# A 32-sequence language-model tower: the batch loop written out, and the decay rows sent to DRAM in one transfer

## The chip, the cores and the metric

The kernel runs on one core of a Trainium2 chip. Five engines work from their own instruction streams and meet at semaphores: TensorE (PE, whose weight loads are listed as PEld), VectorE (DVE), ScalarE (ACT), GpSimd (POOL) and SyncE (SP, which issues nearly all DMAs). The metric is the device time of one execution in microseconds (us), the median of several runs.

## The reference

The input is 32 sequences of 512 token ids. For each sequence:

```
ids  = hash of each token with the one before it          # 262143 buckets
h    = emb_weight[ids] @ proj.T * scale                   # 512 x 256
x    = layernorm(h)
q,k,v,og,i,f = x @ Wq,Wk,Wv,Wog,Wi,Wf                     # i,f: 15*tanh(./15), 8 heads
per token: m' = max(f+m, i); C = exp(f+m-m') C + exp(i-m') k v^T
           n = the same with k alone;  out = (q C) / max(|q n|, exp(-m'))
h    = h + (sigmoid(og) * layernorm(out)) @ Wout.T
h    = h + FFN(layernorm(h))      # sigmoid encoder, 64-wide code, 8 experts (top 2), sigmoid decoder, layernorm
```

All arithmetic is float32. The recurrence over tokens is computed in chunks of 64: inside a chunk as a masked product, between chunks as a carried state C. A query that reads the carried state is first multiplied by a decay, exp(m of the chunk's start minus the running maximum). These decays, one number per token and head, are the **decay rows** of this document.

## The kernel before

One sequence (512 tokens, in the code a batch `b`, of NB = 32) is one unit of work. It passes seven stages: `g` gathers the embedding rows, `h` projects and prepares gates, `c` does the recurrence, `t` the output projection and second layernorm, `f` the encoder and router, `x` the experts and decoder, `l` the last layernorm and the store. The stages are software-pipelined: in step b the gather of sequence b+3, `h` of b+2, `c` of b+1, `t` and `f` of b, `x` of b-1 and `l` of b-2 are interleaved. The table `ORDER` (L284 to L308) writes out by hand, for each engine, the order of the parts in a step; every engine executes its list in order. Semaphores count per sequence.

`run_all` (L317) runs the steps: -3 to 2 written out, then a hardware loop (`Fori`, 13 iterations) whose body holds two steps, an odd one (`i*2+3`) and an even one (`i*2+4`), so steps 3 to 28, and then steps 29 to 33 written out. In the loop the counts that are waited for are worked out in registers.

On PE a step begins with `x_exp0` (the expert product of sequence b-1, L1255 and L1256) and ends with `h_sg` (transposes, L1136). `c_int0` (L1176) is the first product of the carried state with the decayed queries `qd`; on PE's list it follows `x_exp7`.

The decay rows are exponentiated by ACT (`h_dec`, L593) into `dec[96:128]`, 32 rows (4 tiles of 128 tokens by 8 heads) of 128 tokens. Each row is needed on 16 partitions (the 16 query columns of its head), which a trip through DRAM does: `h_dw` (L362) writes the rows, each repeated 16 times, to `gdec`, in four DMAs of 128 pieces of 512 B; `c_dr` (L372) reads `gdec` into `decT`, 128 partitions of one 2 KB piece each. POOL's `c_qd` (L501) multiplies `decT` with the queries, and PE's `c_int0` needs the result. SP's list in a step is

```
c_gw0 c_gw1 c_dr l_store f_gs f_gates h_gd h_dw
```

`h_gd` (L360) writes the gate rows `G` to DRAM (`gd`), `c_gw0` and `c_gw1` (L393) read them back, spread over 64 partitions, into `W`; `c_gw0` waits until `gd` has landed, `c_gw1` until `c_gw0` has. So the two trips through DRAM that a sequence needs begin at the end of one step (`h_gd`, `h_dw`) and end at the beginning of the next (`c_gw0`, `c_gw1`, `c_dr`). POOL's list in the next step is `l_st c_mask0 c_mask1 c_bd1 c_qd c_mask2 ...`, where `c_mask0` (L494) needs `W`.

Of the kernel before, what the change touches and what calls it, by code (L numbers as in the profile page):

```python
# [20 lines left out]
F32 = mybir.dt.float32  # L21
# [6 lines left out]
P = 128  # L28
NB, S = 32, 512
NT = S // P  # L30
TILES = NB * NT
BUCKETS, EDIM, D = 262144, 128, 256
NH, DQK, DV = 8, 16, 32
# [4 lines left out]
NG = NT * NH  # L38
# [23 lines left out]
def bc1(ap, shape):  # L62

    return ap.unsqueeze(1).broadcast_to(shape)


def tower(nc, A, out):
    with ExitStack() as ctx:
        def sb(name, shape, dt=F32):
            return ctx.enter_context(nc.sbuf_tensor(name, shape, dt))  # L70

        def sem(name):
            return ctx.enter_context(nc.semaphore(name))

        def per(name, n):
            return PerBatch(sem(name), n)
# [88 lines left out]
        dec = sb("dec", [P, P])  # L165
        decT = sb("decT", [P, S])
# [46 lines left out]
        vareps4 = sb("vareps4", [P, NT])  # L213
        rs4 = sb("rs4", [P, NT])
        gd = nc.dram_tensor("gd", (2, NG, L), F32, kind="Internal").ap()
        gdec = nc.dram_tensor("gdec", (NH, DQK, NT, P), F32, kind="Internal").ap()
        gs = nc.dram_tensor("gs", (E, S), F32, kind="Internal").ap()

        X01 = ctx.enter_context(nc.psum_tensor("X01", [P, 2, 512], F32))
# [20 lines left out]
        st1, rs_ok, fi_ok, fiT_t, fi8_ok = per("st1", 3), per("rs_ok", 1), per("fi_ok", 2), per("fiT_t", 1), per("fi8_ok", 1)  # L240
        scan, dc_ok, exT_t, exs_ok = per("scan", 16), per("dc_ok", 1), per("exT_t", 1), per("exs_ok", 1)
        rsr_ok = per("rsr_ok", 1)
        carry_t, back_t, dec_ok, dw_in, dr_in, qd_ok = per("carry_t", 1), per("back_t", 1), per("dec_ok", 1), per("dw_in", 64), per("dr_in", 16), per("qd_ok", 1)
        qk_t, kT_ok, qT_ok, qbd_ok = per("qk_t", 2), per("kT_ok", 1), per("qT_ok", 1), per("qbd_ok", 4)
        vh_ok, wv_ok, sg_ok, sgT_t, sgT_ok = per("vh_ok", 1), per("wv_ok", 3), per("sg_ok", 1), per("sgT_t", 1), per("sgT_ok", 1)
        gd_in, gw_in, masked, dm_ok = per("gd_in", 16), per("gw_in", 64), per("masked", 4), per("dm_ok", 4)
# [63 lines left out]
        def run_step(name, parts, b, u, half):  # L310

            for part, *arg in ORDER[name]:
                n = AHEAD[part[0]]
                if not (isinstance(b, int) and not 0 <= b + n < NB):
                    parts[part](b + n, (u + n) % 2, half + (u + n) // 2, *arg)

        def run_all(name, eng, parts):  # L317


            for b in range(-3, 3):  # L320
                run_step(name, parts, b, b % 2, b // 2)
            with eng.Fori(0, (NB - 6) // 2) as i:
                run_step(name, parts, i * 2 + 3, 1, i + 1)
                run_step(name, parts, i * 2 + 4, 0, i + 2)
            for b in range(NB - 3, NB + 2):
                run_step(name, parts, b, b % 2, b // 2)

        NLOADS = 33
# [3 lines left out]
        def _(sp_):  # L332
# [29 lines left out]
            def h_dw(b, u, half):  # L362

                sp_.wait_ge(dec_ok.sem, dec_ok.at(b, 1))
                sp_.sem_inc(passed, 1)
                sp_.wait_ge(dr_in.sem, dr_in.at(b, 0))
                sp_.sem_inc(passed, 1)
                for p in range(NT):
                    rows = slice(96 + NH * p, 96 + NH * (p + 1))
                    sp_.dma_start(gdec[:, :, p, :], bc1(dec[rows], (NH, DQK, P))).then_inc(dw_in.sem, 16)  # L370

            def c_dr(b, u, half):  # L372

                sp_.wait_ge(dw_in.sem, dw_in.at(b, 64))
                sp_.sem_inc(passed, 1)
                sp_.wait_ge(qd_ok.sem, qd_ok.at(b, 0))
                sp_.sem_inc(passed, 1)
                sp_.dma_start(decT[:], gdec.rearrange("h d p t -> (h d) (p t)")).then_inc(dr_in.sem, 16)

            def c_gw(b, u, half, k):  # L380

# [28 lines left out]
            def l_store(b, u, half):  # L410
                sp_.wait_ge(out_ok.sem, out_ok.at(b, 1))
                dst = out[bass.ds(b * S, S), :].rearrange("(c p) d -> p c d", p=P)
                sp_.dma_start(dst, z[:]).then_inc(stored[u], 16)

            run_all("sync", sp_, {"h_gd": h_gd, "h_dw": h_dw, "c_dr": c_dr, "c_gw": c_gw, "f_gs": f_gs, "f_gates": f_gates, "l_store": l_store})
            for u in range(2):
                sp_.wait_ge(stored[u], 16 * NB // 2)
# [7 lines left out]
        def _(pool):  # L425
# [100 lines left out]
            def l_gain(b, u, half):  # L526
# [4 lines left out]

            pool.wait_ge(idx_ok, 1)
            run_all("pool", pool, {"g_rows": g_rows, "h_st": h_st, "h_vh": h_vh, "h_wv": h_wv, "c_mask": c_mask, "c_qd": c_qd, "c_bd": c_bd,
                                   "c_norm": c_norm, "t_st": t_st, "l_st": l_st, "l_gain": l_gain})

        @block.scalar
        def _(act):
# [116 lines left out]
            def x_dec(b, u, half, j):  # L654
                act.wait_ge(z_ok.sem, z_ok.at(b, j + 1))
                act.activation(z[:, 2 * j:2 * j + 2, :], z[:, 2 * j:2 * j + 2, :], ACT.Tanh,
                               scale=0.5).then_inc(tt_ok.sem, 1)

            run_all("act", act, {"h_eT": h_eT, "h_proj": h_proj, "h_gates": h_gates, "h_k": h_k, "h_og": h_og,
                                 "h_sg": h_sg, "h_dc": h_dc, "h_dec": h_dec, "h_ex": h_ex, "c_exp": c_exp, "c_num": c_num, "c_hoT": c_hoT,  # L660
                                 "t_xnT": t_xnT, "f_enc": f_enc, "f_route": f_route, "f_top": f_top, "h_qbd": h_qbd,
# [680 lines left out]
```

## Time and profile before

| | us |
|---|---|
| median of 3 runs | 2236.65 (2227.77 to 2243.83) |
| profiled execution, its own time | 2240.06 |
| span of the profile, first to last instruction | 2238.2 |
| mean granted TensorE clock | 0.962 |
| PE busy | 2069.5 (92%) |
| DVE busy | 1677.6 (75%) |
| POOL busy | 1043.8 (47%) |
| ACT busy | 961.8 (43%) |

The profiled execution is 1.4 us above the span (what lies around the first and last instruction) and 3.4 us above the median of the three timed runs. Engines run side by side, so the busy times are not to be added; what counts is the engine on whose list the work queues up, and what it waits for. A pipeline of equal steps is best read step by step: the boundaries used below are the starts of the last `h_sg` transpose of each step on PE.

### The profile page before, as it was taken

The numbers are of one execution on the slowest core, as the hardware profiler recorded it, in microseconds if no ns is written. First come the engines' busy times: TensorE is split into PE (matmuls) and PEld (weight loads), VectorE is DVE, ScalarE is ACT, GpSimd is POOL, SyncE is SP. The second block draws the span as 40 slices with busy tenths as digits, with TensorE's granted clock in tenths as the row PEclk, the third lists the DMA queues.
The fourth block names the chain that finished last, engine by engine and source line by source line (L and its number), as shares of the span: only waits on it lengthen the run. The fifth ranks groups of instructions, "written<-read, shape, count | busy, mean of one in ns | idle before, by whom it ended". The sixth has DMA issues, their size and how long they took to land.

```text
span 2238.2 us, 46633 instructions
## 1 busy us (share of the span) xinstructions
PE 2069.5 (92%) x14243; PEld 1386.4 (62%) x14243; DVE 1677.6 (75%) x4723; ACT 961.8 (43%) x2561; POOL 1043.8 (47%) x1166
## 2 busy tenths in 40 slices
PE   2678999999999999999999999999999999999986
PEld 2455666666666666666666666666666666666553
DVE  3346888788787778878777887878788787888754
ACT  0343444434444444444444444444444444444311
POOL 1444544545554454455535545544544555444412
PEclk8678999999999999999999999999999999999998
DMA  3112222112222211222221122222112222221111
GB/s 93 34 34 72 82 72 81 60 37 79 82 82 72 79 61 38 78 82 82 72 81 63 44 67 82 82 72 78 61 44 72 82 81 72 81 67 54 48 52 52
DMA packets 66524, 151.68 MB, mean 68 GB/s; under 512 B 12136, under 2 KB 46704, under 8 KB 62064
## 3 DMA queue, kind: packets, MB, share of 16 engines
q1 hardware_dynamic: 62192, 140.23, 19.8%
q0 software_dynamic: 4096, 8.40, 1.4%
q8 instruction: 137, 2.24, 0.4%
q14 instruction: 99, 0.81, 0.1%
HBM read 122.38 MB, written 26.21 MB: 66 GB/s over the span
## 4 chain that ended last, share of the span: by engine, by line
PE 74%; issue 7%; DVE 5%; POOL 4%; DMA 4%; ACT 3%; SPq 2%; POOLq 0%; DVEq 0%; ACTq 0%
PE Y L1283 9%; PE Y L1267 8%; PE X L269 6%; PE X L271 6%; PE X L270 6%; PE Y L1255 5%; PE X L1227 5%; PE Y L1256 4%; PE X L1186 4%; PE X L1203 4%; PE X L1176 3%; ACT hid L651 2%; PE X L1167 2%; PE X L1161 2%; POOL cbd L507 1%
## 5 line engine op out<-in xcount | busy, mean ns | idle before, releaser
L1008 DVE SCALAR_TENSOR_TENSOR hid<-Y,be1n,gb 128x512 f32<-128x512 f32 x512 | 368.5, 747 | 136.3 <-PE Y L1256 129.8
L608 ACT ACTIVATE W<-W,acol 128x64 f32<-128x64 f32 x1024 | 254.9, 334 | 291.6 <-POOL W L494 291.6
L460 POOL TENSOR_TENSOR rs<-vareps,mhalf 128x4 f32<-128x4 f32 x32 | 32.3, 1009 | 666.6 <-DVE vareps L766 666.6
L1267 PE MATMUL Y<-hid,we 128*64 128x512 f32 x1024 | 269.1, 613 | 2.3 <-DVE hid L1008 2.3
L1255 PE MATMUL Y<-conth,we 128*128 128x512 f32 x512 | 238.9, 467 | 34.1 <-issue 30.0
L1283 PE MATMUL Y<-decw,hid 128*128 128x256 f32 x1024 | 237.4, 385 | 4.9 <-ACT hid L651 1.5
L1283 PEld LDWEIGHTS Y<-decw,hid 128*128 128x128 f32 x1024 | 189.4, 190 | 37.7 <-ACT hid L651 13.8
L1256 PE MATMUL Y<-contl,we 128*128 128x512 f32 x512 | 206.5, 403 | 0.0
L507 POOL TENSOR_TENSOR cbd<-cst,blockmask 128x264 f32<-128x264 f32 x224 | 182.9, 837 | 36.5 <-PE X L1176 26.4
L1186 PEld LDWEIGHTS X<-vh,W 128*64 128x64 f32 x4096 | 153.5, 143 | 47.7 <-issue 28.5
L615 ACT ACTIVATE num<-X 128x264 f32<-128x264 f32 x128 | 49.6, 387 | 305.9 <-PE X L1186 305.9
L1255 PEld LDWEIGHTS Y<-conth,we 128*128 128x128 f32 x512 | 99.0, 193 | 126.1 <-issue 71.8
L494 POOL TENSOR_TENSOR W<-W,future 128x512 f32<-128x512 f32 x128 | 164.9, 1298 | 20.9 <-DMA W<-gd 20.9
L751 DVE COPY kg<-X 128x400 f32<-128x400 f32 x128 | 73.1, 571 | 125.8 <-PE X L271 125.8
L451 POOL DMA_INDIRECT e<-in_emb,idxs x128 | 133.5, 1043 | 58.4 <-issue 31.1
L1186 PE MATMUL X<-vh,W 128*64 128x33 f32 x4096 | 157.9, 226 | 0.0
L632 ACT ACTIVATE sp<-X,encb 128x512 f32<-128x512 f32 x128 | 88.3, 690 | 138.3 <-PE X L271 138.3
L473 POOL TENSOR_SCALAR vh<-v,rs,rsr 128x256 f32<-128x256 f32 x256 | 143.2, 571 | 7.2 <-POOL rsr L468 7.2
L1203 PE MATMUL X<-woutT,hoT 128*128 128x256 f32 x512 | 138.2, 417 | 0.0
L1203 PEld LDWEIGHTS X<-woutT,hoT 128*128 128x128 f32 x512 | 104.8, 210 | 42.8 <-issue 25.5
L524 POOL TENSOR_TENSOR rs<-vareps,mhalf 128x4 f32<-128x4 f32 x32 | 33.3, 1041 | 185.0 <-DVE vareps L1033 185.0
L847 DVE TENSOR_TENSOR W<-X,W 128x512 f32<-128x512 f32 x128 | 87.7, 685 | 41.9 <-ACT W L608 41.6
(239 smaller groups left out, 4650.5 us busy)
## 6 DMA issues: line engine op xcount, KB each, us to landing
gb<-gs SPq DMA_DIRECT2D x32, 2048.0 KB, 7.1
W<-gd SPq DMA_DIRECT2D x128, 256.0 KB, 3.9
out<-z SPq DMA_DIRECT2D x32, 512.0 KB, 3.0
gdec<-dec SPq DMA_DIRECT2D x128, 64.0 KB
decT<-gdec SPq DMA_DIRECT2D x32, 256.0 KB, 3.7
e<-in_emb,idxs POOLq DMA_INDIRECT x128, 2.6
W<-in_we SPq DMA_DIRECT2D x2, 512.0 KB
gb<-in_wall SPq DMA_DIRECT2D x1, 784.0 KB
```

What stands on the lines that cost most here:

```text
L269: mm(dst, wh, xh, start=start, stop=False)
L473: pool.tensor_scalar(vh[:, r, c, :, 0:DV], v[:, c, :].rearrange("p (h d) -> p h d", d=DV), rs[:, u, c:c + 1], rsr[:, r, c:c + 1], ALU.mult ...
L494: pool.tensor_tensor(r, r, bc1(future[:], (P, NH, L)), ALU.add).then_inc(masked.sem, 1)
L507: pool.tensor_tensor(cbd[:, slot(s)].rearrange("p (g n) -> p g n", n=HW), bc1(cst[:, s - 1], (P, 2, HW)), blockmask[:].rearrange("p h d -> ...
L608: ins = act.activation(W[:, c, h * L:(h + 1) * L], W[:, c, h * L:(h + 1) * L], ACT.Exp, bias=acol[:, c, h:h + 1], scale=-1.0)
L1008: dve.scalar_tensor_tensor(out=hid[:, ch % 4, :], in0=Y[ch % 2][:], scalar=be1n[:, ch:ch + 1], in1=gb[:, ch // 2, :], op0=ALU.max, op1=ALU ...
L1186: ins = mm(X[2][r * L:(r + 1) * L, h * DV1:(h + 1) * DV1], W[:, c, h * L:(h + 1) * L], vh[:, r, c, h, :], start=False, stop=h == NH - 1)
L1203: ins = mm(X[3 + j][:, c * D:(c + 1) * D], hoT[:, k, (2 * j + c) * P:(2 * j + c + 1) * P], woutT[:, k, :], start=k == 0, stop=k == 1)
L1255: mm(Y[ch % 2][:], w, conth[:], start=True, stop=False)
L1256: mm(Y[ch % 2][:], w, contl[:], start=False, stop=True).then_inc(w1_t.sem, 1)
L1267: mm(Y[2][x:x + M, :], we2[:, ch, :], hid[:, ch % 4, :], start=ch == 1, stop=j == NCH // 2 - 1).then_inc(w2_t.sem, 1)
L1283: ins = mm(Y[j][:, c * D:(c + 1) * D], hid[:, k, t:t + P], decw[:, k, :], start=k == 0, stop=k == 3)
```

## The change

`run_all` writes out all steps from -3 to 33; the loop is gone. The four DMAs of `h_dw` become one of 32 rows by 16 copies by 512 B, with `gdec` laid out as (tile and head, copy, token); `c_dr` therefore reads four pieces of 512 B for each partition where it read one of 2 KB. The semaphore of the write counts 16 for each sequence instead of 64. Nothing else differs.

```diff
-        gdec = nc.dram_tensor("gdec", (NH, DQK, NT, P), F32, kind="Internal").ap()
+        gdec = nc.dram_tensor("gdec", (NG, DQK, P), F32, kind="Internal").ap()
...
-            for b in range(-3, 3):
-                run_step(name, parts, b, b % 2, b // 2)
-            with eng.Fori(0, (NB - 6) // 2) as i:
-                run_step(name, parts, i * 2 + 3, 1, i + 1)
-                run_step(name, parts, i * 2 + 4, 0, i + 2)
-            for b in range(NB - 3, NB + 2):
+            for b in range(-3, NB + 2):
                 run_step(name, parts, b, b % 2, b // 2)
...
-                for p in range(NT):
-                    rows = slice(96 + NH * p, 96 + NH * (p + 1))
-                    sp_.dma_start(gdec[:, :, p, :], bc1(dec[rows], (NH, DQK, P))).then_inc(dw_in.sem, 16)
+                sp_.dma_start(gdec, bc1(dec[96:P], (NG, DQK, P))).then_inc(dw_in.sem, 16)
...
-                sp_.wait_ge(dw_in.sem, dw_in.at(b, 64))
+                sp_.wait_ge(dw_in.sem, dw_in.at(b, 16))
...
-                sp_.dma_start(decT[:], gdec.rearrange("h d p t -> (h d) (p t)")).then_inc(dr_in.sem, 16)
+                sp_.dma_start(decT[:].rearrange("p (c t) -> p c t", t=P), gdec.rearrange("(c h) d t -> (h d) c t", h=NH)).then_inc(dr_in.sem, 16)
```

## Rows read from the trace of the kernel before

**Rows 1.** The page: span; busy time, share of the span and instructions.
```profile
span 2238.2 us, 46633 instructions
PE 2069.5 (92%) x14243; PEld 1386.4 (62%) x14243; DVE 1677.6 (75%) x4723; ACT 961.8 (43%) x2561; POOL 1043.8 (47%) x1166
```

**Rows 2.** Busy time by stretch, the twelve odd steps 5 to 27; clock, DMA last.
```profile
444.66:512.99 68.33, 64.88 (x445) 44.01 (x444) 52.33 (x146) 29.92 (x81) 32.26 (x37) 0.95 0.22 68
...
1620.05:1684.61 64.56, 62.25 (x445) 42.11 (x444) 51.53 (x146) 29.98 (x81) 33.01 (x37) 1.00 0.23 71
...
sum 801.70, PE 768.62 PEld 518.52 DVE 621.88 ACT 359.71 POOL 388.32; mean PE 64.05 PEld 43.21 DVE 51.82 ACT 29.98 POOL 32.36
```

**Rows 3.** The same view, the thirteen even steps 4 to 28.
```profile
381.30:444.66 63.36, 62.40 (x445) 42.02 (x444) 52.53 (x146) 29.98 (x81) 32.81 (x37) 1.00 0.23 72
...
1557.11:1620.05 62.94, 62.31 (x446) 41.93 (x444) 52.55 (x146) 29.98 (x81) 32.84 (x37) 1.00 0.23 73
...
sum 824.78, PE 811.40 PEld 546.15 DVE 679.20 ACT 389.79 POOL 424.99; mean PE 62.42 PEld 42.01 DVE 52.25 ACT 29.98 POOL 32.69
```

**Rows 4.** The same view, steps 2, 3 (the loop's first) and 29.
```profile
254.35:317.72 63.37, 62.43 (x446) 42.03 (x445) 51.72 (x146) 29.95 (x81) 33.23 (x37) 1.00 0.24 72
317.72:381.30 63.58, 62.40 (x445) 42.14 (x444) 52.18 (x146) 29.82 (x81) 32.91 (x37) 1.00 0.23 72
2007.78:2071.55 63.77, 62.44 (x445) 41.85 (x444) 52.45 (x146) 30.14 (x81) 28.73 (x32) 1.00 0.21 67
```

**Rows 5.** Waits of PE: total us, times, longest.
```profile
PE Y L1255 <- issue: 30.0, 12, 3.7
```

**Rows 6.** PE in order of time (start, us) at the start of step 5.
```profile
448.15 0.76 PE L1255 MATMUL Y<-conth,we 128*128 128x512 f32 x1 [3.21 <-issue]
448.71 0.63 PE L1256 MATMUL Y<-contl,we 128*128 128x512 f32 x1
```

**Rows 7.** Busy time by stretch, step 5 after its first 2 us.
```profile
446.70:453.50 6.80, 5.35 (x13) 4.24 (x14) 3.27 (x11) 0.00 (x0) 0.90 (x2) 0.50 0.45 121
```

**Rows 8.** DMA queues, 444.6 to 448.2 us.
```profile
q8 instruction: 1, 0.02, 1.5%
```

**Rows 9.** SP in order of time, from step 3 into step 4.
```profile
378.12 0.33 SPq L360 DMA_DIRECT2D gd<-G  x1
379.03 3.41 SPq L370 DMA_DIRECT2D gdec<-dec  x4
382.81 5.70 SPq L393 DMA_DIRECT2D W<-gd  x4
388.81 0.34 SPq L378 DMA_DIRECT2D decT<-gdec  x1
```

**Rows 10.** The same stretch, POOL and PE where step 4 uses the decay.
```profile
392.89 1.29 POOL L501 TENSOR_TENSOR qd<-qT,decT 128x512 f32<-128x512 f32 x1 [2.07 <-DMA decT<-gdec]
394.28 0.67 PE L1176 MATMUL X<-cbd,qd 128*64 128x264 f32 x4 [0.33 <-issue]
```

**Rows 11.** PE at the same place of step 22.
```profile
1569.70 0.67 PE L1176 MATMUL X<-cbd,qd 128*64 128x264 f32 x4
```

**Rows 12.** All waits of POOL for the decay.
```profile
POOL qd L501 <- DMA decT<-gdec: 47.1, 30, 2.3
```

**Rows 13.** One line's DMAs: issue ns min/median/max; us to landing (L360 first).
```profile
L360 SPq DMA_DIRECT2D gd<-G x32: 325/330/340, 66.8 to 2067.9; - x32
DMA to landing us min/median/max: 1.8/3.5/6.1
...
L413 SPq DMA_DIRECT2D out<-z x32: 388/415/425, 275.1 to 2234.8; - x32
```

**Rows 14.** DMA queue (packets, MB, share): gdec writes 381.1-384.05; decT read 391.33-392.31; store 600.71-603.7.
```profile
q1 hardware_dynamic: 459, 0.22, 40.6%
...
q1 hardware_dynamic: 93, 0.16, 55.5%
...
q1 hardware_dynamic: 528, 0.52, 50.2%
```

More of the change, by code:

```diff
@@ L242, in tower @@
         rsr_ok = per("rsr_ok", 1)
-        carry_t, back_t, dec_ok, dw_in, dr_in, qd_ok = per("carry_t", 1), per("back_t", 1), per("dec_ok", 1), per("dw_in", 64), per("dr_in", 16), per("qd_ok", 1)
+        carry_t, back_t, dec_ok, dw_in, dr_in, qd_ok = per("carry_t", 1), per("back_t", 1), per("dec_ok", 1), per("dw_in", 16), per("dr_in", 16), per("qd_ok", 1)
         qk_t, kT_ok, qT_ok, qbd_ok = per("qk_t", 2), per("kT_ok", 1), per("qT_ok", 1), per("qbd_ok", 4)
```

## The prediction, made before the changed kernel ran

> **What bounds the kernel now.** I read the page first, for the engine: PE is busy for 92% of the span [rows 1], so only what PE stands still for, or does slowly, can be won. Then busy time by stretch, cut at the steps' boundaries. The twelve odd steps 5 to 27 last 801.70 us together, 66.81 each, and the thirteen even steps between them 824.78, 63.44 each [rows 2, 3]. The same instructions run in both: 445 matmuls, and DVE, ACT and POOL are busy for the same time. What differs is PE, busy for 64.05 us instead of 62.42 [rows 2, 3], and mostly the clock: 0.95 in step 5, 1.00 in the even steps. The shortest odd step, 23, shows 1.00 too and still takes 64.56 [rows 2, 3].
>
> An odd step opens the loop's body, but it could also be slow because it is odd (the other of two buffers). The steps outside the loop decide that. Step 2, written out, takes 63.37; step 3, odd, in the loop, but entered from written-out code, takes 63.58; step 29, odd and written out, 63.77 [rows 4]. None is near 66.8. So the excess belongs to the jump back, and there are twelve of these for thirteen iterations.
>
> The waits of PE show it directly: before the step's first matmul PE stands idle, with no releaser, twelve times, 30.0 us in all, the longest 3.7 [rows 5]. In step 5 it is 3.21 us; the matmuls after it then take 0.63 us [rows 6], and the clock for 6.8 us is 0.50, the lower level of 1.2 GHz [rows 7]. Beside the idle stretch the instruction queue of the DMA moves a block [rows 8]: it looks like code being fetched from the jump's target.
>
> The decay rows are the second thing to read, in SP's order of time and then in POOL's and PE's. SP issues the gate rows at 378.12, is busy for 3.41 us with the four decay writes, issues `W` at 382.81 and the decay read at 388.81 [rows 9]. POOL has by then waited 2.07 us for it, and multiplies from 392.89 for 1.29 us; PE's `c_int0` starts right behind that, at 394.28, after 0.33 us idle [rows 10]. POOL waits for this read in 30 of 32 sequences, 47.1 us in all [rows 12]. Where the multiplication is in time, PE has no idle time there: step 22, at 62.94 us the shortest even one [rows 3, 11].
>
> **The loop written out.** It removes twelve jumps back on each of the five engines; PE's decides, because the others' lists have slack. Price of one, as whole steps: 66.81 - 63.44 = 3.37; twelve are 40.4 us. An odd step without its jump should look like step 29 or step 3 rather than the even mean; with the mean of these, 63.67, it is 3.14 and 37.7. I take 39. The idle time alone is 30.0 [rows 5]; the rest, some 9, is the low clock, less what PE then doesn't wait for later in the step. What else leaves with the loop, the arithmetic on registers, costs nothing now: steps 2 (written out) and 4 (in the loop) both take 63.4 us [rows 3, 4]. What comes in is more code in DRAM, each block run once. Inside an iteration code also runs straight on, over two steps, and the even steps show nothing of it.
>
> **One write for four.** SP's 3.41 us [rows 9] become one issue. It has 512 pieces, like the store of the output, whose issue takes 0.415 us [rows 13]; the four taken together are the other end, 3.41. I take 0.42, because of the equal count, so SP is free 3.0 us sooner. But the next entry, `c_gw0`, waits for the gate rows: issued at 378.12, landing after 3.5 us in the median [rows 9, 13], so at 381.6; today that is hidden behind the decay writes. With 0.3 us of SP's own waits `c_gw0` goes out at 381.9 instead of 382.81: 0.9 sooner. Ends: 0 (the gate rows can take 6.1 us [rows 13]) and 1.2. `c_gw1` and `c_dr` follow from the landing of `c_gw0`, so the shift reaches the decay read. The write itself lands with time to spare: it goes out at 379, and is asked for only after `c_gw0` has landed.
>
> **Four pieces for one in the read.** No row shows reads of 512 B in the steady state. Nearest: the 512 B writes, 459 packets with 40.6% of 16 DMA engines in 2.95 us, 42 ns each; the store's 1 KB packets, 50.2% of 2.99 us for 528, 45 ns; the read's own 2 KB pieces, 55.5% of 0.98 us for 93 packets (17 of them of 4 bytes, counted as nothing), 0.11 us [rows 14]. On each of 16 DMA engines 8 pieces of 2 KB are 0.9 us; 32 of 512 B are 1.35 at 42 ns, so 0.45 later. Ends: 0 (cost by bytes alone) and 2.7 (each piece as dear as 2 KB). I take 0.45, the row of equal size. SP's issue grows from 0.34 to about 0.42 [rows 9, 13].
>
> Net, the read lands 0.9 - 0.45 - 0.1 = 0.35 us sooner, about PE's idle time at `c_int0` (0.33 [rows 10]). The step gains what PE stood still there: 0.3 us, for 29 steps or so, 9 us. Ends: 12 (0.4 each, step 22 against step 4 [rows 3]), and with no shift at SP a loss of 0.55 in 31 steps, 17. POOL's later entries come sooner, and nobody waits for them. Behind a late read stand, on POOL, `c_mask2` and the rest of its list; behind a late `c_int0` all of PE.
>
> **The sum.** 39 + 9 = 48 against the profiled execution's 2240.06 gives 2192; the median of the three runs is 3.4 lower, 2236.65, and from it I get 2189.
>
> **Rivals.** *The loop's gain alone*: the read comes as late as now, or up to half a us later, because `c_gw0` meets the gate rows' landing or the pieces are dearer. For it: SP waits there for something that today is just hidden. 2236.65 - 39 = 2198, and up to 17 more, 2215.
>
> *The jump is cheap*, and the 3 us are something that returns with every second step and stays when the loop is gone. Then the decay's 9 us alone would come, 2228. For it: the rows name no releaser of these stops [rows 5]. Against it: steps 3 and 29 are odd and have none of it [rows 4], and the idle times count twelve, as the jumps do [rows 5]. The Trainium skill (Advanced Engine Details and Errata, section Control Flow Timing) speaks for it: it puts a branch at about 51 ns and compare and branch at about 108, by which twelve jumps would be 2 us, an estimate from that page. The 3.21 us at step 5 [rows 6] speak against its being the whole price here.
>
> *Part of the jump's price stays*, with some fetches late in long straight code or the clock falling elsewhere: half of 39 gives 2208 to 2217.
>
> *Slower, by the decay read.* It sits on PE's list at `c_int0`, so each us that it is late, past today's idle time, is a us of 31 steps, and a stop of 3.2 us was also followed by the low clock [rows 6, 7]. It decides from 39 / 31 = 1.3 us net. At the dear end, 2.7 later and 0.9 sooner, it is 1.8 late: 56 us, 2254, and if every stop also brought 6.8 us of half clock [rows 7], 3.4 us lost, 2359. Against it: 42 ns for pieces of that size [rows 14].
>
> **Chances.** Forecast (2176 to 2200) 0.53; the loop alone (2194 to 2215) 0.29; part stays 0.08; cheap jump 0.04, in which I include that the change does not do what it says (one write that is split again as it is issued, code that still jumps); slower 0.06. The time is the likeliest case's, 2189. The range is 2175 to 2213: below, both terms at their good ends (40.4 + 12, 2184) and 9 for the spread of the runs before (2228 to 2244); above, nearly all of the loop alone. About 1% is what a measurement of this kernel can tell from no change. Faster by over 1% is below 2214: 0.53 + 0.28 + 0.06 = 0.87; within 1% the cheap jump and what is left, 0.08; slower 0.05, the dear read less its mildest part.
>
> **What would show it.** After the change: no idle PE before `x_exp0`; every step 63 to 63.7 us, odd as even, and a clock of 1.00 throughout the middle; one `gdec` write a sequence with an issue near 0.42 us; `W` issued by the landing of `gd`; POOL's wait for `decT` shorter than 1.6 us in the mean, and `c_int0` without idle time. It is wrong on the loop if odd steps stay near 66.8 or idle times without a releaser turn up elsewhere on PE; wrong on the decay if the read takes clearly over 4.5 us to land or if POOL's wait and PE's idle time at `c_int0` grow.

## The result, and the profile after

The changed kernel takes 2171.76 us (median of 4 runs, 2169.08 to 2175.02), the kernel before beside it 2235.35 (4 runs, 2227.77 to 2243.83): a ratio of 0.9715, 95% interval 0.9677 to 0.9753. That is 64 us, where 48 were forecast. The direction was right, but the time lies 3 us below the stated range of 2175 to 2213. The profiled execution took 2171.87.

The page, against [rows 1]:

```profile
span 2170.1 us, 41928 instructions
PE 2040.9 (94%) x14243; PEld 1372.1 (63%) x14243; DVE 1665.4 (77%) x4723; ACT 962.0 (44%) x2561; POOL 1054.3 (49%) x1166
```

The same work, 68.1 us shorter in this pair of profiled executions. Busy time by stretch says where: all odd steps (5 to 27), then all even ones (4 to 28), as in [rows 2, 3], and then the middle as a whole.

```profile
sum 751.99, PE 746.35 PEld 504.16 DVE 617.73 ACT 359.55 POOL 395.74; mean PE 62.20 PEld 42.01 DVE 51.48 ACT 29.96 POOL 32.98
...
sum 813.43, PE 808.10 PEld 546.51 DVE 672.15 ACT 389.67 POOL 428.28; mean PE 62.16 PEld 42.04 DVE 51.70 ACT 29.97 POOL 32.94
...
187.50:2085.30 1897.80, 1875.14 (x13307) 1261.29 (x13305) 1548.54 (x4370) 889.25 (x2374) 972.13 (x1058) 1.00 0.23 72
```

The odd steps give 801.70 - 751.99 = 49.7 us, the even ones 824.78 - 813.43 = 11.4; the rest, 7 us, lies ahead of step 4 and behind step 28. Odd and even are alike now, 62.67 and 62.57 each; PE is busy for 62.2 of that, at a clock of 1.00 from 187 to 2085 us. In the middle little but PE's own work is left.

Waits, of POOL and of PE (total us, times, longest). There is no line any more that answers to [rows 5], the stop ahead of the step's first matmul (now L1248).

```profile
POOL qd L494 <- DMA decT<-gdec: 62.3, 32, 3.2
...
PE X L1169 <- issue: 4.0, 8, 1.2
```

PE's idle time without a releaser at `c_int` (L1169) fell from 6.5 us in 14 waits to 4.0 in 8. The 2.5 us between them are less than the 9 that the decay was to bring there. POOL's wait for the decay did not shrink but grew, from 47.1 us [rows 12] to 62.3. So the two are not one thing.

Three more parts are needed from here on. `c_us1` (L1161 in before, L1154 now) holds PE's state update and scores for the second tile of 128 tokens. It waits for DVE's `c_p0` (L847, now L840), which multiplies `W` with the first tile's scores; `W` has by then passed POOL's masks and ACT's exponentials. `l_norm` (L1038, now L1031) is four DVE instructions of the last layernorm, and it stands ahead of `c_p0` on DVE's list.

The stretch of [rows 9, 10], in order of time, at the boundary of steps 7 and 8 (step 8 starts at 627.04): SP, POOL, DVE and PE. POOL's `cbd` (L500) is a copy of the carried state that `c_int` needs.

```profile
624.08 0.31 SPq L355 DMA_DIRECT2D gd<-G  x1
624.74 0.60 SPq L363 DMA_DIRECT2D gdec<-dec  x1
626.99 6.42 SPq L386 DMA_DIRECT2D W<-gd  x4
633.59 0.45 SPq L371 DMA_DIRECT2D decT<-gdec  x1
...
632.38 2.54 POOL L487 TENSOR_TENSOR W<-W,future 128x512 f32<-128x512 f32 x2
634.88 0.79 POOL L500 TENSOR_TENSOR cbd<-cst,blockmask 128x264 f32<-128x264 f32 x1
637.61 1.28 POOL L494 TENSOR_TENSOR qd<-qT,decT 128x512 f32<-128x512 f32 x1 [1.94 <-DMA decT<-gdec]
...
632.73 3.41 DVE L1031 TENSOR_SCALAR z<-z,mvf,rs 128x256 f32<-128x256 f32 x4
636.33 0.68 DVE L840 TENSOR_TENSOR W<-X,W 128x512 f32<-128x512 f32 x1
...
637.37 0.46 PE L1154 MATMUL X<-wv,kg 64*64 64x132 f32 x8
639.31 0.67 PE L1169 MATMUL X<-cbd,qd 128*64 128x264 f32 x4
```

`W` goes out at 626.99, 0.05 us ahead of the step's start; in step 4 of before it went out 1.51 after it. The same places of step 4 of before (start 381.30), POOL, DVE and PE:

```profile
387.37 2.70 POOL L494 TENSOR_TENSOR W<-W,future 128x512 f32<-128x512 f32 x2 [0.54 <-DMA W<-gd]
...
387.26 3.72 DVE L1038 TENSOR_SCALAR z<-z,mvf,rs 128x256 f32<-128x256 f32 x4
391.16 0.68 DVE L847 TENSOR_TENSOR W<-X,W 128x512 f32<-128x512 f32 x1
...
391.94 0.46 PE L1161 MATMUL X<-wv,kg 64*64 64x132 f32 x8 [0.25 <-issue]
```

Before, POOL stood waiting for `W` to land when it began the two masks, and PE stood still not only at `c_int0` but already 2.3 us earlier, at `c_us1` (L1161). Of this first place the prediction says nothing.

The table holds medians in us, counted from the step's start, over the 13 even steps of before and over steps 4 to 28 of the other kernels, read from the same order of time. "Loop out" and "four writes" are e1 and e3 below.

| | before, even | loop out (e1) | four writes (e3) | after | e4 | e5 | e9 |
|---|---|---|---|---|---|---|---|
| gate rows landed | 0.03 | -0.17 | -0.02 | 0.03 | -0.16 | -0.10 | -0.06 |
| last decay write issued | 1.01 | 0.86 | 0.87 | -1.72 | -1.69 | -1.71 | -1.71 |
| first `W` starts | 1.38 | 1.05 | 1.09 | 0.18 | 1.62 | 0.05 | 0.09 |
| first `W` landed | 6.16 | 5.78 | 5.87 | 4.73 | 6.58 | 5.16 | 5.49 |
| decay read landed | 11.53 | 11.28 | 11.42 | 10.62 | 4.03 | 5.69 | 5.98 |
| `c_qd` starts (POOL) | 11.59 | 11.34 | 11.49 | 10.69 | 10.08 | 8.60 | 10.35 |
| `c_us1` starts (PE) | 10.75 | 10.43 | 10.49 | 10.32 | 11.17 | 11.04 | 10.37 |
| `c_int0` starts (PE) | 12.98 | 12.73 | 12.88 | 12.27 | 13.11 | 12.99 | 12.32 |
| step | 63.36 | 63.13 | 63.23 | 62.49 | 63.01 | 63.05 | 62.22 |

### The profile page after: what moved, and what is told of

Same layout as the page of the kernel before. It is cut to its first block, busy times and chain, and to the rows that moved or that the text cites. A ratio compares the mean times of both kernels' runs of the same rounds, so it can differ in the third digit from the quotient of the medians.

```text
span 2170.1 us, 41928 instructions
## 1 busy us (share of the span) xinstructions
PE 2040.9 (94%) x14243; PEld 1372.1 (63%) x14243; DVE 1665.4 (77%) x4723; ACT 962.0 (44%) x2561; POOL 1054.3 (49%) x1166
## 4 chain that ended last, share of the span: by engine, by line
PE 74%; POOL 7%; issue 6%; ACT 4%; DVE 3%; DMA 3%; SPq 1%; POOLq 0%; DVEq 0%; ACTq 0%
PE Y L1276 9%; PE Y L1260 8%; PE X L269 6%; PE X L271 6%; PE X L270 6%; PE X L1220 5%; PE Y L1248 5%; PE X L1179 4%; PE Y L1249 4%; PE X L1196 3%; ACT hid L644 3%; PE X L1169 2%; POOL W L487 2%; POOL cbd L500 2%; PE X L1160 2%
## 5 line engine op out<-in xcount | busy, mean ns | idle before, releaser
L453 POOL TENSOR_TENSOR rs<-vareps,mhalf 128x4 f32<-128x4 f32 x32 | 32.3, 1010 | 665.0 <-DVE vareps L759 665.0
L1248 PE MATMUL Y<-conth,we 128*128 128x512 f32 x512 | 233.9, 457 | 3.9 <-DVE hid L1001 2.1
L500 POOL TENSOR_TENSOR cbd<-cst,blockmask 128x264 f32<-128x264 f32 x224 | 192.3, 882 | 12.2 <-PE X L1169 9.4
L1248 PEld LDWEIGHTS Y<-conth,we 128*128 128x128 f32 x512 | 96.7, 189 | 89.9 <-issue 47.3
L1196 PE MATMUL X<-woutT,hoT 128*128 128x256 f32 x512 | 124.8, 387 | 0.0
L840 DVE TENSOR_TENSOR W<-X,W 128x512 f32<-128x512 f32 x128 | 87.6, 684 | 42.6 <-ACT W L601 42.3
L1196 PEld LDWEIGHTS X<-woutT,hoT 128*128 128x128 f32 x512 | 95.0, 191 | 38.3 <-issue 25.5
L544 ACT ACTIVATE hh<-X 128x256 f32<-128x256 f32 x128 | 49.0, 383 | 155.9 <-PE X L271 155.6
```

Source lines behind the costliest of these rows:

```text
L500: pool.tensor_tensor(cbd[:, slot(s)].rearrange("p (g n) -> p g n", n=HW), bc1(cst[:, s - 1], (P, 2, HW)), blockmask[:].rearrange("p h d -> ...
L1196: ins = mm(X[3 + j][:, c * D:(c + 1) * D], hoT[:, k, (2 * j + c) * P:(2 * j + c + 1) * P], woutT[:, k, :], start=k == 0, stop=k == 1)
L1248: mm(Y[ch % 2][:], w, conth[:], start=True, stop=False)
```

## The experiments

Each kernel was timed in three rounds beside the kernel before on the same chip: e1, e2, e4 and e5 on one, where the kernel before took 2236.14 us, the others on a second, where it took 2237.61. Ratios are to these, with a 95% interval.

**e1, the loop written out alone.** Before, with

```
-            for b in range(-3, 3): ...
-            with eng.Fori(0, (NB - 6) // 2) as i: ...
-            for b in range(NB - 3, NB + 2):
+            for b in range(-3, NB + 2):
```

> The kernel before with its steps written out, the four decay writes and the old layout kept. Theory A (the loop is worth what its twelve jumps cost, and what the forecast missed lies in the decay path): steps of 63.4 us throughout, twelve times 3.4 us less, 2196 us, ratio 0.982. Rival B (written-out code is faster in every step, and the decay path is worth the 9 us of the forecast): 2181 us or less, steps near 62.8.

Measured: 2189.22 us against 2236.14, ratio 0.9789 [0.976, 0.9817]. The loop is worth 47 us, not 39, and the time lies between what the two theories gave. Sums of the odd and of the even steps:

```profile
sum 758.01, PE 748.69 PEld 504.23 DVE 620.71 ACT 359.39 POOL 396.87; mean PE 62.39 PEld 42.02 DVE 51.73 ACT 29.95 POOL 33.07
...
sum 820.83, PE 811.15 PEld 546.13 DVE 676.11 ACT 389.41 POOL 428.80; mean PE 62.40 PEld 42.01 DVE 52.01 ACT 29.95 POOL 32.98
```

Odd steps lose 43.7 us, and the even ones, which hold no jump back of PE, 4.0. Both come down to the same 63.1 to 63.2, below the 63.4 of before's even steps. So 0.3 us a step came from something other than the jump. SP shows it (step 8 starts at 636.62):

```profile
634.31 3.18 SPq L365 DMA_DIRECT2D gdec<-dec  x4
637.68 5.98 SPq L388 DMA_DIRECT2D W<-gd  x4
```

From the end of the decay writes to `W` it is 0.19 us here and 0.37 in the even steps of before; there two register instructions stand between them, 0.08 and 0.10 us from their start to the next one's. The writes themselves end 0.15 sooner. Together `W` starts 0.33 us sooner, lands 0.38 sooner, and `c_us1` starts 0.32 sooner.

**e2, the decay part alone.** After, with the loop put back.

> The kernel before, its loop kept, with the one decay write and the new layout. Theory A: W goes out 1 us or more sooner and the step is 0.9 us shorter, but only where PE does not stop at a jump before it, since there POOL has caught up already: some 20 steps, 18 us, 2218 us, even steps 62.5 and odd ones still near 66.5. Rival B: 9 us, 2226. Rival C (the two parts simply add): 30 steps, 27 us, 2208.

Measured: 2230.59 us, ratio 0.9978 [0.9963, 0.9994]. The time lies above what any of the three gave. The parts alone give 47 and 5.5, and together 64: they don't add. The sums of the odd and of the even steps, and then, from the waits of PE, the stop at the start of an odd step:

```profile
sum 809.86, PE 768.05 PEld 519.54 DVE 630.05 ACT 359.38 POOL 386.19; mean PE 64.00 PEld 43.29 DVE 52.50 ACT 29.95 POOL 32.18
...
sum 812.74, PE 808.01 PEld 546.13 DVE 676.35 ACT 390.13 POOL 425.08; mean PE 62.15 PEld 42.01 DVE 52.03 ACT 30.01 POOL 32.70
```

```profile
PE Y L1253 <- issue: 39.3, 12, 3.6
```

The even steps are as short as after's, 62.52: they have the decay's whole gain. The odd ones are longer than before's, 67.49 against 66.81, because the stop at the jump grew from 30.0 to 39.3 us. PE arrives at the jump 0.9 us earlier, because the even step ahead of it is that much shorter, but the code behind it hardly does. The block of 16 KB on the instruction queue starts 0.74 us behind the step's start in the median of the twelve, where in before, in the median, it starts with the step; in both kernels PE goes on 2.6 to 3.2 us after the block's start. As long as the loop is there, its jumps take back in every second step what the decay gives.

**e3, the new layout with four writes.** After, with

```
-                sp_.dma_start(gdec, bc1(dec[96:P], (NG, DQK, P)))...
+                for p in range(NT):
+                    rows = slice(96 + NH * p, 96 + NH * (p + 1))
+                    sp_.dma_start(gdec[NH * p:NH * (p + 1)], bc1(dec[rows], (NH, DQK, P)))...
```

and with the semaphore's count at 64 again.

> The changed kernel with the decay written by four DMAs again, in the new layout, and read in four pieces of 512 B as there. Theory A (SP's time for four issues keeps W back, the layout counts for nothing): as the written-out kernel with the old decay path, 2189 us, steps of 63.1, W issued about 1 us after the step's start and not 0.2. Rival E (the layout, or the pieces of the read, make the difference): as the changed kernel, 2172 us, or slower than 2195 if the small pieces cost.

Measured: 2196.94 us, ratio 0.983 [0.9805, 0.9856], 8 us slower than e1 (the intervals overlap; its even steps are 3.0 us longer over thirteen) and 25 slower than after. SP in order of time, with a step start at 633.52, and then the sum of the even steps:

```profile
631.21 3.20 SPq L365 DMA_DIRECT2D gdec<-dec  x4
634.60 6.03 SPq L388 DMA_DIRECT2D W<-gd  x4
```

```profile
sum 823.83, PE 811.77 PEld 545.74 DVE 676.36 ACT 389.68 POOL 429.84; mean PE 62.44 PEld 41.98 DVE 52.03 ACT 29.98 POOL 33.06
```

`W` starts 1.09 us into the step, as theory A has it, and the read lands 0.14 us later than e1's. By itself the layout gains nothing. The time lies past the 2195 from which, by rival E, the small pieces cost; the 8 us to e1 that they would be are hardly clear of noise. All of the gain is in the one issue, which frees SP 2.6 us sooner.

**e6, only PE loops; e8, only PE is written out.** Before, with the loop kept for PE alone, or for all but PE:

```
+            if name != "pe":        # e8: name == "pe"
+                for b in range(-3, NB + 2):
+                    run_step(name, parts, b, b % 2, b // 2)
+                return
```

> The kernel before, old decay path, with the loop kept on PE alone; the other four engines have their steps written out. Theory A (the price of the jump is PE's own, code that has to be fetched before PE can go on): twelve stops of 2 to 3.5 us remain, odd steps 66 to 67, even ones 63.1, 2225 to 2235 us. Rival F (the stops come from other engines' jumps): near 2190.

> The kernel before, old decay path, with PE's steps written out and the loop kept on the other four engines. Theory A: no stop without a releaser on PE, nearly the whole gain of the loop: 2190 to 2203 us, at most 0.5 us a jump left through SP, whose W is later after its own jump. Rival F: odd steps stay 2 us or more longer than even ones, 2215 or above.

Measured: e6 2228.11 us, ratio 0.9963 [0.9947, 0.998]; e8 2210.55, ratio 0.988 [0.9849, 0.991]. From the waits of PE, and the sum of the odd steps, of e6:

```profile
PE Y L1259 <- issue: 28.7, 12, 3.3
```

```profile
sum 796.02, PE 764.13 PEld 518.07 DVE 621.16 ACT 358.76 POOL 386.82; mean PE 63.68 PEld 43.17 DVE 51.76 ACT 29.90 POOL 32.24
```

and the same two of e8, with one of DVE's waits between them:

```profile
PE Y L1259 <- DVE hid L1012: 14.9, 17, 1.2
...
DVE hid L1012 <- issue: 43.2, 12, 3.8
```

```profile
sum 772.77, PE 752.35 PEld 502.22 DVE 617.33 ACT 359.60 POOL 396.20; mean PE 62.70 PEld 41.85 DVE 51.44 ACT 29.97 POOL 33.02
```

e6 came as theory A has it. With PE alone in a loop nearly all of the stop is there, 28.7 us, so it is PE's own jump. e8 lies between theory A's 2203 and rival F's 2215. PE there waits for DVE some 4 us into each of the twelve odd steps 5 to 27, 1.0 to 1.2 us, and DVE itself stops twelve times with no releaser just before, 3.6 us each. Before has no such wait of DVE, e1 and e6 have 0.6 us in two: it is DVE's own jump, hidden until then behind PE's. And `W` starts 1.05 us into the step in e6, where SP is written out, and 1.45 in e8, where it loops: the 0.3 us a step of e1 goes with the others' lists, SP's among them, not with PE's.

**e4, e5: the decay read ahead of the `W` transfers.** After, with SP's list changed to `c_dr c_gw0 c_gw1` (e4) or `c_gw0 c_dr c_gw1` (e5) in place of `c_gw0 c_gw1 c_dr`.

> The changed kernel with SP's list c_dr, c_gw0, c_gw1: the decay read goes out some 5 us sooner, but W waits behind it until the decay write has landed, 1.0 to 1.5 us later than in the changed kernel. Theory A (the gain comes from W, where the step's chain over POOL, ACT and DVE begins): 0.5 to 0.9 us a step are lost again, 2187 to 2198 us. Rival D (the gain comes from the decay read landing sooner): no slower than the changed kernel, 2172 or below.

Measured: 2190.57 us, ratio 0.9805 [0.9777, 0.9832], as theory A has it. The decay read lands 6.6 us sooner and the step is 0.5 us longer. SP, POOL and PE (step 8 starts at 635.94):

```profile
637.00 0.36 SPq L371 DMA_DIRECT2D decT<-gdec  x1
637.55 5.89 SPq L386 DMA_DIRECT2D W<-gd  x4
...
642.38 2.71 POOL L487 TENSOR_TENSOR W<-W,future 128x512 f32<-128x512 f32 x2 [1.09 <-DMA W<-gd]
645.75 1.27 POOL L494 TENSOR_TENSOR qd<-qT,decT 128x512 f32<-128x512 f32 x1
...
646.78 0.46 PE L1154 MATMUL X<-wv,kg 64*64 64x132 f32 x8 [0.45 <-issue]
```

POOL no longer waits for the decay at all, and PE stands still at `c_us1`, because `W` is late: 24.5 us in 32 waits without a releaser, where after has 2.3 in 3. When `W` goes out matters more here than when the decay lands.

> The changed kernel with SP's list c_gw0, c_dr, c_gw1: the decay read is issued right behind the first half of W, 4 us sooner, and only the second half of W comes some 0.5 us later. Theory A: POOL's wait of 1.9 us for the decay goes, but PE has hardly any idle time left there: 0 to 0.3 us a step, 2163 to 2172 us. Rival D (POOL's wait for the decay is what holds the step): about 1 us a step, 2142 us.

Measured: 2179.67 us, ratio 0.9755 [0.9725, 0.9785]: 8 us slower than after, with `W` and the decay both early, and outside what either theory gave. POOL, DVE and PE (step 8 starts at 626.09); the second DVE row is the last of the four of the first, by itself:

```profile
634.69 1.32 POOL L494 TENSOR_TENSOR qd<-qT,decT 128x512 f32<-128x512 f32 x1
...
631.78 4.38 DVE L1031 TENSOR_SCALAR z<-z,mvf,rs 128x256 f32<-128x256 f32 x4
634.80 1.36 DVE L1031 TENSOR_SCALAR z<-z,mvf,rs 128x256 f32<-128x256 f32 x1
636.34 0.68 DVE L840 TENSOR_TENSOR W<-X,W 128x512 f32<-128x512 f32 x1
...
637.12 0.46 PE L1154 MATMUL X<-wv,kg 64*64 64x132 f32 x8 [0.64 <-DVE W L840]
```

The four `l_norm` instructions of DVE take 4.38 us where they took 3.41. The last of them takes 1.36; in after it took 0.40:

```profile
635.75 0.40 DVE L1031 TENSOR_SCALAR z<-z,mvf,rs 128x256 f32<-128x256 f32 x1
```

In after POOL stood waiting for the decay just then (from 635.67 to 637.61). In e5 it multiplies, from 634.69 to 636.01, and the DVE instruction ends 0.15 us behind that. Two others of after end just so: 0.15 behind POOL's second mask (634.92) and 0.15 behind its `cbd` (635.67). Over steps 4 to 28 the fourth takes 1.37 us in the median of e5, and 0.40 in that of after. The Trainium skill (SBUF — State Buffer, section Who interferes with whom) says that DVE and GpSimd share a pair of SBUF ports under an exclusive lock, that `tensor_scalar` is among the DVE instructions which can take the pair (in the modes that use two ports), and that whoever comes first holds it for the whole instruction while the other is fully blocked. These rows agree, with POOL first; in which mode `l_norm` ran no row shows. No list of waits names it. It shows only as a longer instruction, and here `c_p0` (L840) and PE's `c_us1` stand behind it: 23.1 us in 27 waits for `c_p0`, against 7.6 in 6 in after.

**e9, e5 with POOL's pause put back.** e5, with one line at the head of `c_qd`:

```
+                pool.wait_ge(p_ok.sem, p_ok.at(b, 1))
```

so that POOL lets DVE finish `c_p0` before it multiplies.

> The changed kernel with SP's list c_gw0, c_dr, c_gw1, and POOL made to wait before c_qd until DVE has finished c_p0. With the list alone the step was 0.6 us longer than in the changed kernel, DVE's fourth l_norm took 1.36 us instead of 0.40 while POOL worked, and c_us1 came 0.7 us later. Theory G (DVE's l_norm stands still while POOL's tensor operations run; in the changed kernel POOL's wait for the decay happens to let it through): l_norm back to 0.40, c_us1 back to 10.3 us after the step's start, steps 62.5 or a little less, 2165 to 2173 us. Rival H (c_us1 is late because the first half of W lands later beside the decay read): steps stay 63.0, 2180 us.

Measured: 2160.09 us (2158.72 to 2164.09) against 2237.61, ratio 0.9668 [0.9643, 0.9693]: 20 us better than e5 by one more wait, and the fastest of all, below even theory G's 2165; against after 12 us by the medians and 8 by the step (0.27 us in 31 steps). DVE, POOL and PE, in a step that starts at 623.66; the second row is again the last of the four:

```profile
629.35 3.42 DVE L1032 TENSOR_SCALAR z<-z,mvf,rs 128x256 f32<-128x256 f32 x4
632.37 0.40 DVE L1032 TENSOR_SCALAR z<-z,mvf,rs 128x256 f32<-128x256 f32 x1
632.95 0.68 DVE L841 TENSOR_TENSOR W<-X,W 128x512 f32<-128x512 f32 x1
...
633.72 1.28 POOL L495 TENSOR_TENSOR qd<-qT,decT 128x512 f32<-128x512 f32 x1 [1.42 <-DVE W L841]
...
633.99 0.46 PE L1155 MATMUL X<-wv,kg 64*64 64x132 f32 x8
```

The fourth `l_norm` is back at 0.40, also in the median of steps 4 to 28, and `c_us1` starts 10.37 us into the step (after: 10.32). `W` does land 0.8 us later than in after, with the read between its halves, but that decides nothing: `c_us1` doesn't move. The gain over after, 0.26 us, comes at `c_int3`, 25.6 us into the step. `c_int3` starts 0.13 us behind the end of ACT's copy `num` in the median of after. The copy stands on ACT's list behind the exponentials of the fourth tile, and these wait for POOL's fourth mask. POOL and ACT, in step 8 of after (22 us into it) and then in the same step of e9:

```profile
648.72 1.27 POOL L487 TENSOR_TENSOR W<-W,future 128x512 f32<-128x512 f32 x1
650.03 2.02 ACT L601 ACTIVATE W<-W,acol 128x64 f32<-128x64 f32 x8 [0.55 <-POOL W L487]
...
644.83 1.26 POOL L487 TENSOR_TENSOR W<-W,future 128x512 f32<-128x512 f32 x1
646.13 2.02 ACT L602 ACTIVATE W<-W,acol 128x64 f32<-128x64 f32 x8
```

In e9 the mask, behind an earlier `c_qd`, ends 0.5 us sooner in its step, and ACT has no idle time there.

## Where the prediction was right, and which steps of it failed

The time lies below the range, and 16 us of the gain stand in no term of the sum. Two steps failed, both by putting something at nothing. What leaves with the loop besides the jumps "costs nothing now", it says; it was worth some 8 us. And the decay was priced at `c_int0` alone, because POOL's later entries come sooner "and nobody waits for them"; PE does wait for one of them, and for `W` at `c_us1`, and this part brought 17.5 us where 9 were forecast. What a jump costs, and how far `W` moves, were right in mechanism and in size.

**The jump back: right.** The stop is PE's own jump (e6), it goes with the loop (e1), and odd steps are then as even ones. The Trainium skill (Runtime: NRT & Kernel Launch, section Instruction fetch mechanics) says that a taken branch whose target isn't loaded waits for a fetch of it. The traces agree: at each of the twelve jumps of before a block of 16 KB starts on the instruction queue, and PE goes on 2.6 to 3.04 us after that start. The rival that the jump is cheap, with the 51 to 108 ns of that skill's Advanced Engine Details and Errata (Control Flow Timing), is out. An odd step without it takes 63.17 us (e1), 3.64 less than in before; 0.30 of this is the next point, which even steps have too, so the jump itself was worth 3.34, and twelve of them 40 us, against 39.

**What else leaves with the loop was not free: the first step that failed.** "Costs nothing now: steps 2 (written out) and 4 (in the loop) both take 63.4 us" is the sentence that hid this term. Step 2 does have the short way from the decay writes to `W`, 0.19 us. But its four writes took 3.44 us, against 3.22 in the median of e1's steps 4 to 28, so `W` started no sooner, 1.35 us into the step. Two steps equal in sum were not equal in parts. The term is 0.23 us in the median step of e1, 0.3 in the mean, and some 8 us in all: 40 + 8 is the 47 measured, within 1. Of the 0.33 us by which `W` starts sooner, 0.18 are the two register instructions; why the four writes end 0.15 sooner without the loop stays open.

**One write for four: right in the issue, short in the effect, the second step that failed.** `W` starts with the gate rows' landing, 0.87 us sooner than in e1, as forecast (0.9). The write's issue took 0.60 us, not 0.42, and hides. The read, to its landing:

```profile
L371 SPq DMA_DIRECT2D decT<-gdec x32: 427/448/1067, 74.8 to 2011.5; - x32
...
DMA to landing us min/median/max: 3.6/4.2/5.5
```

The read takes 4.2 us to land, where before took 3.7: the 0.45 that was forecast. But that agrees by luck: 0.3 of it was there in e1 already (4.0), where the pieces are still 2 KB. Between e1 and after it is 0.15, and the read lands 0.66 sooner, not 0.35. Its value was priced at one place, PE's idle time at `c_int0`, 0.3 us. Measured from e1 to after the step gains 0.64: 0.10 by `c_us1`, 0.37 between that and `c_int0`, and 0.14 at the `c_int` after that, 21 us into the step. Over 31 steps that is about 20 us, and 17.5 were measured, against 9. "POOL's later entries come sooner, and nobody waits for them" is the step that failed. PE's later `c_int` do wait behind that list. `c_int1` starts 0.05 us behind the end of POOL's third `cbd`, which stands behind `c_qd`, in all 13 even steps of before and in 24 of 25 steps of e1; this is the 0.14. In e9 `c_int3` gains 0.26 more by POOL's fourth mask. And 0.33 us of idle time in one step [rows 10] was taken as nearly all that there was to win; rows at `c_us1`, which stood in the same order of time, were not looked at.

**The check on POOL's wait was the wrong check.** "POOL's wait for `decT` shorter than 1.6 us in the mean" failed (62.3 us over 32 waits is 1.95) although the step got shorter, because POOL itself arrives about a us sooner; in e1, with the old decay path, it was 64.6 us already. A wait measures the distance between two things that both moved; the start of PE's matmul is what counts. That wait is even of use: it is the time in which DVE's fourth `l_norm` runs undisturbed (e5 against e9).

**The sum of parts.** 39 + 9 treats the two as independent. In the even steps they partly do the same: 0.23 for the loop, 0.88 for the decay, 0.87 for both, since `W` that waits for the gate rows' landing no longer cares for register arithmetic. In the odd steps the jump swallows the decay's gain (e2). So the 64 us can be split as 47 and 17.5 only in the order in which e1 stands first.

**The rivals.** The loop's gain alone (2198 to 2215) did not come, though its condition did: `W` does wait for the gate rows. Part of the jump's price stays: no, the middle's clock is 1.00 and no stop turns up elsewhere. Slower by the read: it lands 0.5 us dearer, not 1.3 or more.

## What to carry to other kernels

A loop with a long body can cost a fetch of code at each jump back, and once the bound engine's jump is gone the next engine's comes out; until then, gains ahead of the jump are lost at it. When a queue's transfer moves, follow it to every place on the bound engine that waits for what it brings, or for what stands behind that on the next engine's list, and not only to the one with the largest wait; check by start times, not by the wait. An engine kept waiting may be doing another a service: where VectorE and GpSimd work side by side, look at the durations of VectorE's instructions as well as at the waits.

## What the runs showed that was not expected

- One VectorE instruction, `l_norm` on 128x256, takes 0.40 us while POOL stands and, in the steps shown, 0.83 to 1.36 beside POOL's tensor operations. Taking a wait away from POOL lost 8 us (e5), and a wait on another event gained 20 (e9).
- A jump back costs more when PE arrives earlier: 30.0 us over twelve in before, 39.3 in e2. What sets the moment at which the block is fetched stays open.
- With PE alone out of the loop, DVE's own jump comes out: DVE stops twelve times, 43.2 us, and PE waits for it 1.0 to 1.2 us in each odd step (e8).
